# Cross-attention and mixture of experts: expert stages in units of two blocks or groups

**Profiler page.** The page is one execution under the profiler, slowest core; times in us unless marked ns, Lnnn a source line. Parts: engine busy times, 40 slices in busy tenths (PEclk is TensorE's granted clock), DMA queues, the critical chain, the costliest instruction groups (busy, mean ns, idle before and its releaser), DMA issues.

```text
span 972.0 us, 23429 instructions
## 1 busy us (share of the span) xinstructions
PE 842.5 (87%) x8125; PEld 525.5 (54%) x8125; DVE 692.7 (71%) x1400; ACT 547.6 (56%) x1022; POOL 598.9 (62%) x690
## 2 busy tenths in 40 slices
PE   4989898898988987899988788878899999999896
PEld 2555555555554653445547677777644444444453
DVE  1456676768768678999765677434679888878986
ACT  3655555555554445456545455555566666766664
POOL 6245647557463766777885444444487877788761
PEclk9998898989989899999999999999999999999998
DMA  4044627164412237111115989999311121111100
GB/s 153 14 141 123 173 63 201 41 183 122 130 54 93 70 74 117 49 47 49 57 45 125 191 193 200 197 205 189 108 35 37 36 55 36 49 34 47 45 25 22
DMA packets 177238, 93.01 MB, mean 96 GB/s; under 512 B 86454, under 2 KB 171638, under 8 KB 176886
## 3 DMA queue, kind: packets, MB, share of 16 engines
q1 hardware_dynamic: 168950, 74.95, 32.7%
q0 software_dynamic: 8192, 16.79, 6.2%
HBM read 28.01 MB, written 46.92 MB: 77 GB/s over the span
## 4 chain that ended last, share of the span: by engine, by line
PE 33%; DMA 7%; issue 5%; DVE 5%; POOL 5%; ACT 2%; POOLq 0%; SPq 0%; DVEq 0%; ACTq 0%
PE ps L1660 9%; PE ps L1662 8%; PE ps L1661 8%; DMA xrow<-slot_rows_in 7%; POOL k_st L664 3%; PE ps L1725 2%; PE ps L1726 2%; PE ps L1727 2%; DVE w_in L1231 2%; ACT q_st L895 1%; POOL stage L675 1%; DVE w_in L1216 1%; DVE v_z L1209 1%; PE ps L1742 1%; PE ps L1744 1%
## 5 line engine op out<-in xcount | busy, mean ns | idle before, releaser
L889 ACT ACTIVATE v_z<-ps 128x512 f32<-128x512 f32 (+1 forms) x256 | 152.5, 596 | 190.1 <-PE ps L1662 119.5
L664 POOL TENSOR_TENSOR k_st<-w_in,q_st 128x512 f16<-128x512 f32 (+1 forms) x140 | 162.1, 1159 | 144.1 <-ACT q_st L895 118.2
L895 ACT ACTIVATE q_st<-w_in 128x512 f16<-128x512 f32 (+1 forms) x256 | 159.7, 624 | 45.7 <-DVE w_in L1231 44.8
L608 POOL DMA_INDIRECT slot_rows_in<-xrow,idx x128 | 133.0, 1039 | 38.2 <-issue 35.6
L1209 DVE TENSOR_TENSOR v_z<-v_z,ps 128x512 f32<-128x512 f32 x176 | 120.4, 684 | 46.1 <-PE ps L1662 39.1
L675 POOL DMA_INDIRECT stage<-slot_rows_out,idx x128 | 128.2, 1002 | 31.3 <-issue 26.9
L1660 PE MATMUL ps<-x2t_hi,w_hi 128*128 128x512 f16 x384 | 146.6, 382 | 0.3 <-DVE w_in L1216 0.3
L1662 PE MATMUL ps<-x2t_hi,w_lo 128*128 128x512 f16 x384 | 146.6, 382 | 0.0
L1661 PE MATMUL ps<-x2t_lo,w_hi 128*128 128x512 f16 x384 | 146.6, 382 | 0.0
L985 DVE TENSOR_REDUCE negmax<-ps 128x8 bf16<-128x1024 f32 x64 | 78.3, 1223 | 71.0 <-PE ps L1432 66.5
L1231 DVE TENSOR_TENSOR w_in<-v_z,ps 128x512 f32<-128x512 f32 x176 | 120.2, 683 | 2.1
(11 more groups left out here) (204 smaller groups left out, 1757.7 us busy)
## 6 DMA issues: line engine op xcount, KB each, us to landing
slot_rows_in<-zeros SPq DMA_DIRECT2D x16, 1024.0 KB, 9.0
w_in<-w_all_dram SPq DMA_DIRECT2D x48, 184.0 KB, 3.3
slot_rows_out<-x2tf SPq DMA_DIRECT2D x16, 256.0 KB, 3.8
slot_rows_out<-xn SPq DMA_DIRECT2D x16, 256.0 KB, 2.7
slot_rows_out<-o_t SPq DMA_DIRECT2D x16, 256.0 KB, 2.6
slot_rows_out<-v_st SPq DMA_DIRECT2D x16, 256.0 KB, 2.9
stage<-x_dram SPq DMA_DIRECT2D x8, 256.0 KB, 3.7
stage<-ctx_dram SPq DMA_DIRECT2D x8, 256.0 KB, 2.8
```

The lines of the kernel that those rows point to most:

```text
L608: g.indirect_dma_start(xs[:, :], bass.IndirectOffsetOnAxis(ap=idx[:, done:done + 1], axis=0), xrow[:, i, :], None).then_inc(s_scat[done % ...
L664: g.tensor_tensor(h_lo[at[0], at[1], :], h_f[at[0], at[1], :], h_hi[at[0], at[1], :], ALU.subtract).then_inc(s_hl, 1)
L889: a.activation(sg[rows, k, :], bank(k)[rows, :], ACT.Silu).then_inc(s_sg, 1)
L895: a.activation(h_hi[rows, k, :], h_f[rows, k, :], ACT.Copy).then_inc(s_hh, 1)
```

**Starting point.**

| what | before |
|---|---|
| median of 3 runs, us | 969.98 (967.1 to 975.28) |
| profiled execution, time, us | 973.83 |
| profiled execution, span, us | 972.0 |
| TensorE busy, us | 842.5 (87%) |
| VectorE busy, us | 692.7 (71%) |
| ScalarE busy, us | 547.6 (56%) |
| GpSimd busy, us | 598.9 (62%) |
| mean granted TensorE clock | 0.965 |

**Computes.**

```python
def _mlp(x, gw, uw, dw):
    return jax.nn.silu(x @ gw.T) * (x @ uw.T) @ dw.T
...
x = hidden_states.reshape(B * S, H)
rw = _route(x, gate_w, gate_bias)
expert_out = jax.vmap(lambda gw_, uw_, dw_: _mlp(x, gw_, uw_, dw_))(Wg, Wu, Wd)
routed = jnp.einsum('eth,te->th', expert_out, rw)
shared = _mlp(x, Sg, Su, Sd)
out = (routed + shared).reshape(B, S, H)
```

**Change tried.** The unit of the sequence becomes two blocks, or two groups. Silu, the products, the rounding and the remainder are one instruction over 1024 columns. Gate takes banks 0 and 1 and up takes banks 2 and 3 in every unit, so there is one turn of these banks and not two. The rounded halves have two buffers of 1024 columns each (two slices of another tile serve as the second). The unrounded values and the two intermediates have one buffer of 1024 columns, which held two items before. Down products still come two items later, which are now two units. In the last dense stretch GpSimd takes the remainder of the shared unit and of every fourth unit (before: every second block), VectorE the others. Loads of groups and their stores are issued in pairs, the stores four groups behind. TensorE reads the expert offsets of eight groups at a time (before: two). The places of the side work (routing, expansion of the weights) are renumbered.

```diff
-N_SHARED = RB + RS + SB + 1
-N_GROUPS = N_SHARED + SC * RS
-N_LAST = N_GROUPS + NGR
-NI = N_LAST + DM * RB - N_SHARED
+PB = RB // 2
+N_SHARED = PB + 1 + (SB + 1) // 2
+N_GROUPS = N_SHARED + SC
+N_LAST = N_GROUPS + NGR // 2
+NI = N_LAST + DM * PB - N_SHARED
+READ = 8
+EXPAND_AT = (0, 2, 8, 13)
...
+        def blocks_of(j):
+
+            return (RR, RR + 1) if j == 0 else (2 * j - 2, 2 * j - 1)
+
+        def pair(n, k=2):
+            return bank(n, k).rearrange("p (k t) -> p k t", k=k)
...
         def by_pool(n):
             m, j = dense_at(n)
-            return m is None or j < RS or n >= N_LAST and j % 2 == 1
+            return m is None or j == 0 or n >= N_LAST and j % 4 == 1
...
             def load_group(g):
-                wait(sp, s_u, N_GROUPS + g - XB + 1 if g >= XB else 0)
+                wait(sp, s_u, N_GROUPS + (g - XB) // 2 + 1 if g >= XB else 0)
...
-            for g in range(NGR):
-                if g + XB < NGR:
-                    load_group(g + XB)
-                store_group(g)
+            for g in range(0, NGR + XB, 2):
+                for k in (g, g + 1):
+                    if k + XB < NGR:
+                        load_group(k + XB)
+                for k in (g - XB, g - XB + 1):
+                    if k >= 0:
+                        store_group(k)
...
             def silu(n):
-                rows, k = rows_of(n), n % 2
+                rows = rows_of(n)
                 act.wait_ge(s_g, n + 1)
-                wait_product(act, n - 2)
-                a.activation(sg[rows, k, :], bank(k)[rows, :], ACT.Silu).then_inc(s_sg, 1)
+                wait_product(act, n - 1)
+                a.activation(sg[rows, :, :], pair(0)[rows, :, :], ACT.Silu).then_inc(s_sg, 1)
...
             def gate_up(n):
-                k = n % 2
                 dve.wait_ge(s_sg, n + 1)
                 dve.wait_ge(s_u, n + 1)
-                v.tensor_tensor(gu[:, k, :], sg[:, k, :], bank(2 + k), ALU.mult).then_inc(s_gup, 1)
+                wait(dve, s_h, n)
+                v.tensor_tensor(gu, sg, pair(2), ALU.mult).then_inc(s_gup, 1)
...
             def low(n):
                 low_waits(dve, n)
-                k = n % 2
-                v.tensor_tensor(h_lo[:, k, :], h_f[:, k, :], h_hi[:, k, :], ALU.subtract).then_inc(s_hlv, 1)
+                v.tensor_tensor(h_lo[n % 2], h_f, h_hi[n % 2], ALU.subtract).then_inc(s_hlv, 1)
 
             def hidden(n):
-                k = n % 2
                 m, j = dense_at(n)
-                r = j - RS
+                q, last = (block // SB for block in blocks_of(j))
                 wait_product(dve, n)
-                wait_low(dve, n - 2)
-                if r % SB == 0:
-                    dve.wait_ge(s_rwe, NS * m + r // SB + 1)
-                v.tensor_tensor(h_f[:, k, :], gu[:, k, :], bank(4 + r // SB % 2), ALU.mult).then_inc(s_h, 1)
+                wait_low(dve, n - 1)
+                dve.wait_ge(s_rwe, NS * m + last + 1)
+                weights = pair(4) if last > q else bank(4 + q % 2).unsqueeze(1).to_broadcast([128, 2, CT])
+                v.tensor_tensor(h_f, gu, weights, ALU.mult).then_inc(s_h, 1)
```

More of the change, by code:

```diff
@@ L210, in build @@
         sum8 = cmp_b[:, :, :].rearrange("p b e -> p (b e)")[:, 0:D]
-        h_hi, h_lo = (st.rearrange("p k j t -> p k (j t)") for st in (q_st[:, :, :, :], k_st[:, :, :, :]))
+        h_hi, h_lo = ([st.rearrange("p k j t -> p k (j t)") for st in pair]
+                      for pair in ((q_st[:, :, :, :], sel_s[:, 0:2]), (k_st[:, :, :, :], sel_s[:, 2:4])))
         y_s, o_st = xnt, xn
@@ L662, in low @@
                 low_waits(pool, n)
-                at = rows_of(n), n % 2
-                g.tensor_tensor(h_lo[at[0], at[1], :], h_f[at[0], at[1], :], h_hi[at[0], at[1], :],
-                                ALU.subtract).then_inc(s_hl, 1)
+                rows, h = rows_of(n), n % 2
+                g.tensor_tensor(h_lo[h][rows, :, :], h_f[rows, :, :], h_hi[h][rows, :, :], ALU.subtract).then_inc(s_hl, 1)
             def gather(i, k):
@@ L681, in _ @@
                     low(n)
-                if n == 1:
+                if n == 0:
                     deviation2(NC - 1)
-                if n == RS + 1:
+                if n == 3:
                     x2t_low(NC - 1)
-                for e in spread(n, 2, N_SHARED + 2, ST * TK - early):
+                for e in spread(n, 1, N_SHARED + 1, ST * TK - early):
                     scatter((early + e) // TK, (early + e) % TK)
-                for e in spread(n, N_LAST + 1, NI - 14, ST * TK):
+                for e in spread(n, N_LAST + 1, NI - 7, ST * TK):
                     gather(e // TK, e % TK)
@@ L917, in _ @@
                     silu(n)
-                if (m, j) == (0, RS + 4):
+                if n == 5:
                     exp_gate(NC - 1, TAIL)
@@ L932, in _ @@
                     m2, j2 = dense_at(n - 2)
-                    if j2 == RB - 1:
+                    if j2 == PB - 1:
                         y_copy(m2, n - 2)
-                    if grouped(n - 2) and n % 2 == 0:
-                        slot_rows(n - 2 - N_GROUPS)
+                    if grouped(n - 2):
+                        slot_rows(2 * (n - 2 - N_GROUPS))
                 for e in row_weighing(n):
@@ L1315, in _ @@
                 m, j = dense_at(n)
+                if n < NI and not direct(n):
+                    gate_up(n)
+                if 1 <= n <= NI and not by_pool(n - 1):
+                    low(n - 1)
                 if n < NI:
@@ L1319, in _ @@
                     else:
[L1320 to L1325, removed]
+                        hidden(n)
+                if n == 0:
                     residual(NC - 1, TAIL)
                     x2_moments(NC - 1, tail("wo") + 1, TAIL)
[L1328 to L1348, removed]
@@ L1359, in _ @@
-                if n >= 7 and dense_at(n - 7)[1] == RB - 1:
-                    output(dense_at(n - 7)[0])
+                if n == 2:
+                    pick_experts()
+                    sum_weights()
+                if n == 3:
+                    weigh_experts(NC - 2)
+                if n == 6:
+                    expert_scores(NC - 1, tail("gate") + 1, TAIL)
+                if n == 7:
+                    group_scores()
+                if n == 8:
+                    compare_groups()
@@ new lines, in _ @@
+                if n == 9:
+                    keep_groups()
+                if n == 10:
+                    find_best()
+                    pick_experts()
+                if n == 12:
+                    sum_weights()
+                    weigh_experts(NC - 1)
+                if grouped(n - 2):
+                    slot_rows(2 * (n - 2 - N_GROUPS) + 1)
+                if grouped(n):
+                    for step in (2 * (n - N_GROUPS - 1), 2 * (n - N_GROUPS - 1) + 1):
+                        if 0 <= step < SC * ROW_STEPS:
+                            row_weights(step // ROW_STEPS, step % ROW_STEPS)
+                        elif 0 <= step - SC * ROW_STEPS < 6:
+                            join_weights(step - SC * ROW_STEPS)
@@ L1361, in _ @@
+                if N_SHARED <= n - 2 < N_GROUPS:
+                    add_shared(n - 2 - N_SHARED)
+                if n >= 4 and dense_at(n - 4)[1] == PB - 1:
+                    output(dense_at(n - 4)[0])
                 for i, part in combining.get(n, ()):
@@ L1693, in dense_item, with down @@
             def dense_item(m, j):
-                return m * RB + j + (N_LAST - N_SHARED if m * RB + j >= N_SHARED else 0)
+                return m * PB + j + (N_LAST - N_SHARED if m * PB + j >= N_SHARED else 0)
             def down_place(block):
                 return block if block >= RR else block % SB * NS + block // SB
-            def down(n, block, start=False, stop=False):
+            def down(n, m, j):
+                if j == 0:
+                    wait(pe, s_yc, m)
                 wait_low(pe, n)
-                split_product(bank(6), bass.ds(2 * WC + down_place(block) * 128, 128), h_hi[:, n % 2, :], h_lo[:, n % 2, :],
-                              start, stop).then_inc(s_d, 1)
+                for i, block in enumerate(blocks_of(j)):
+                    ins = split_product(bank(6), bass.ds(2 * WC + down_place(block) * 128, 128), h_hi[n % 2][:, i, :],
+                                        h_lo[n % 2][:, i, :], j == 0 and i == 0, j == PB - 1 and i == 1)
+                ins.then_inc(s_d, 1)
             def y_transpose(m):
@@ L1714, in expert, with group_gate_and_up @@
                 return w[:, bass.ds(base + first, EI)]
[L1716 to L1727, removed]
+            def group_gate_and_up(n):
+                u = n - N_GROUPS
+                wait(pe, s_sg, n)
+                for g in (2 * u, 2 * u + 1):
+                    pe.wait_ge(s_xl[g % XB], 16 * (g // XB + 1))
+                for first, base, signal in ((0, 0, s_g), (2, WC, s_u)):
+                    if first:
+                        wait_product(pe, n - 1)
```

(108 more changed lines are left out.)

51 lines of the change are left out of this document (17 added, 34 removed).

**After the run.** New time over old: 1.0362, so slower.

The changed kernel takes 1007.1 us (median of 4 runs, 1003.35 to 1010.36) against 972.46 for the kernel before (median of 4 runs, 967.1 to 975.28). The ratio is 1.0362, with a 95% interval of 1.0292 to 1.0431: slower by 3.6%. The profiled execution spans 1008.1 us against 972.0.

A forecast was written before the change was run, and what follows sets the result against it. Bounds taken: VectorE in the first dense stretch, DMA in the groups, the TensorE-elementwise round trip in the last. Savings of 20 and 5 us, less 4 for transitions and drain and 1 for groups, led to 950 us, range 936 to 966.

The forecast's parts named there:

- The step that failed: Last dense stretch: VectorE work 3.9 us beside TensorE products 3.9, real unit put at 4.05; 62 units save 20 us.
- The terms: VectorE work of a unit: 1223 ns per 1024-column instruction; two products 2.45 us, lows 0.85, combining 0.55.
- now has the length of a further block before its down product: GpSimd's low half (remainder) becomes about 2.3 us, but was said to have a further block's length before its down product.
- The premise: Group stage: DMA engines full (share 1.02, 197 GB/s) while TensorE has slack, so pairing gives nothing there.
- the price of 1 us: Group stage: coarser buffer turns were to cost 1 us.
- The first dense stretch was to gain 5 us: First dense stretch: VectorE is the limit; rid of 0.4 us of VectorE per unit, it saves 5 us.
- The rival named for a slower kernel: Groups: paired loads with two buffer pairs idle DMA, 0.8 us more per pair; 985 us; slower by over 1%: 0.08.
- Its other half: Same rival, dense part: VectorE, near 95% full, gives no dense gain.

**Why the prediction was wrong.**

The forecast was 950 us, 2.1% faster, with a range of 936 to 966; measured were 1007.1 us, 3.6% slower.

**The main cause.** The change keeps the memory of the unrounded hidden values at 1024 columns. Before, that was two items of 512; now it is one unit. The write of a unit therefore waits for the remainder of the unit just before it, and the elementwise engines close a ring: product, silu of the next unit, rounding, remainder, next product. In the stage of the groups one round takes 5.66 us (1.31 + 0.92 + 1.18 + 2.25), and 23 of the 31 intervals between pairs are that long, while the 48 products of TensorE need about 4 (24 at 0.11 us and 24 at 0.056, by neighbouring starts in the timeline). With two buffers, from memory already there, and nothing else changed, the kernel took 957.7 us in place of 1007.1, the groups 162.6 us in place of 187.5 and the last dense stretch 281.9 in place of 305.9. This repair leaves the banks of PSUM at one turn and the loads in pairs, so neither of these cost the time that it gave back. Moving the groups' remainder from GpSimd (2.12 us) to VectorE (1.22), still with one buffer, shortened the ring to 4.72 us, the groups to 167.0 us and the kernel to 981.87. Making the kernel before, with its instructions of 512 columns, wait as with one buffer cost it 9.4%.

**The step that failed** is the one that priced a unit by the work of each engine: VectorE 3.9 us beside TensorE 3.9, "I put the real unit at 4.05", for 20 us saved in the last dense stretch. The terms were right (1223 ns forecast for an instruction, 1218 measured), and 4.0 is what a unit takes once the buffer is doubled: 456 products in 100 us at 18.2 a unit, weights' expansion included, make 25 units. But that is the time of a unit only where units overlap. With the single buffer even the better part of the last stretch ran at 328 products in 80 us, 4.4 us a unit, as before the change; in the whole of the last stretch VectorE waited 22.3 us for GpSimd's remainders, and 2.3 us with two buffers. The diff took the wait for the remainder from two items back to one, and the sum never followed that wait round. It counted the remainder on GpSimd as late but harmless ("now has the length of a further block before its down product"), looking only at the reader of the result and not at the next writer of its input.

**The groups** were said to be limited by full DMA engines (share 1.02, 197 GB/s), so that pairing would cost 1 us there. It cost 19.5, and the limit was not one: with the second buffer, a later weighting and shorter reads together the same stage moved 223 GB/s and took 147.1 us. The premise failed, and with it the price of 1 us. What held the stage at 168.0 us before the change was not tested.

**The gathers were not in the sum at all.** In the last dense stretch GpSimd gathers the rows of the sparse chunks, eight gathers to a tile of 128 tokens, and ScalarE weights them. Renumbering the side work to units cut their lead. Weighting of tile i begins at unit 5 + 3.50 i of the last stretch, and its last gather is issued in unit 1 + 3.375 (i + 1), so the first tile had a lead of 0.6 unit, 1.3 blocks, where the old numbering gave 2.2 blocks: weighting from block 10, the last of its eight gathers, at 1.174 a block, in block 1 + 6.8. ScalarE stood 21.8 us between 730 and 810 us waiting for gathers, where it had waited 0.6 us in this stretch before the change. With the weighting two units later the kernel took 989.59 us, the last stretch 289.0 in place of 305.9. That is a second cause, of 17 us.

**The offset reads were in the diff and not in the sum.** Reads for eight groups at a time hold TensorE for up to 1.9 us, more than its slack of 1.7 in a ring of 5.66. At four of the seven bursts that show in the intervals, the clock also fell to 1.2 GHz for the products behind (0.42 us each, not 0.27), and these intervals were 7.32 to 7.80 us against 6.13 to 6.21 at the three where it did not. With the offsets read for two groups at a time, the stage of the groups took 178.5 us, 9.0 less, and 30 of its 31 intervals were 5.66 or 5.67 us, the ring alone. The Trainium skill, "TensorE: Matmul & The Clock Gate", section "What's actually happening", says that the throttled state is the default and activity releases it; the trace agrees, as the granted clock is 0.50 behind the idle time and rises again under the products.

**What was right.** The first dense stretch was to gain 5 us and gained 4.6. VectorE takes the remainder itself there, in 1.22 us, and was the busiest engine before and after (18.98 and 19.13 of 20 us in the window from 400 us). That the saved work made this gain was not tested by itself, and the close figure is in part luck: 0.4 us of VectorE for each of the 28 units of routed experts would be 11 us, and the forecast of 5 gave no reason for taking less. The rival named for a slower kernel, 985 us from DMA engines idle between paired loads, got the side right by a wrong mechanism. Its 0.8 us more for each pair of groups is near the 0.6 measured (19.5 us over 32 pairs), but TensorE waited for a load only once in this stage after the change, 1.4 us, against 13.6 us before, and the repair that left the loads in pairs made the stage shorter than before. Its other half, no gain in the last dense stretch, came true through the buffer and the late gathers.

**What to carry to other kernels.**

When instructions are merged into longer ones in the same memory, count the buffers in units, not in bytes: two items of half size become one of full size, and every wait "two back" becomes "one back". Before summing the work of engines, walk each such wait round from a write to the next write of the same buffer, with the queue order in between, and take the longer of ring and work. Look for in-place steps: here one freed the second buffer. When a schedule is renumbered in coarser units, compute the lead of each side transfer again.

**What the runs showed that was not expected.**

- A DMA share of about 1.0 was no ceiling. The loads and stores of the groups ran at 197 GB/s with a share of 0.99 to 1.02 before, and at 223 GB/s with 1.11 when the units came faster.
- Moving the groups' remainder to VectorE, which was already busier than GpSimd there, made the stage 20.5 us shorter, since VectorE takes 1.22 us for it and GpSimd 2.12. The Trainium skill, "GPSIMD Engine Reference", section "4.1 Engine selection", puts such two-input operations at about twice VectorE's time on GpSimd; here it was 1.74 times.
- The clock fell to 0.56 as a mean of 10 us, in the kernel after, behind a wait of 5.69 us of ScalarE for a gather, for which TensorE stood 3.64 us:

```profile
780.00:790.00 10.00, 5.96 (x27) 2.39 (x26) 3.57 (x4) 3.29 (x6) 6.42 (x6) 0.92 0.11 25
790.00:800.00 10.00, 9.16 (x25) 3.48 (x24) 6.83 (x6) 4.33 (x8) 4.47 (x4) 0.56 0.06 16
```

In the second window TensorE is shown busy for 9.16 us and ran 25 products, 0.43 us apart and not 0.215. A stall of another engine is paid for a second time in TensorE's slower products, while the busy share looks high.
